# Two of sixteen row groups turned by VectorE in 32 by 32 blocks in a recommendation tower

## The chip, the cores and the metric

One core of a Trainium2 chip runs the kernel. The metric is the device time of one execution in microseconds (us): 108.54 as the median of three runs (108.33 to 108.56).

## The reference

A batch of 512 samples goes through a tower of a recommendation model. For each sample 26 table rows of 128 numbers are looked up (`e`), the dense features join them as a 27th, all pairs of the 27 are multiplied, and three layers follow:

```python
e = jnp.stack([tbl_0[ids[:, 0]], ..., tbl_25[ids[:, 25]]], axis=1)
combined = jnp.concatenate([dense[:, None, :], e], axis=1)      # 512 x 27 x 128
inter = jnp.einsum('bfd,bgd->bfg', combined, combined)          # one 27 x 27 product per sample
z = jnp.concatenate([dense, inter[:, iu0, iu1]], axis=1)        # the 351 pairs above the diagonal
h = jnp.concatenate([z, dense], axis=1)                         # 607 columns
h = jnp.maximum(h @ W_top1 + b_top1, 0.0)                       # 512
h = jnp.maximum(h @ W_top2 + b_top2, 0.0)                       # 256
y = h @ W_top3                                                  # 1
```

## The kernel before

The batch is worked in four tiles (t = 0 to 3) of 128 samples. All features end in `feat`, 128 partitions (the 128 numbers of a row) by sample by 28 slots (27 features and a spare one).

Ten small tables are not gathered: TensorE multiplies them by one-hot columns for the whole batch (`hot_products`, L262 and L263), which fills about the first half of the span. VectorE and ScalarE make the one-hot columns meanwhile. The other 16 tables are gathered by GpSimd, one indirect DMA for each table and tile (L231), 64 in all, in the order of the tiles. Four tables make a group (t, g); each group has a semaphore `gathered[t][g]`.

A gathered row lies along a partition, one partition per sample, and has to be turned. `turn_rows` (L266 to L276) waits for the group's gathers and for a free half of the PSUM buffer `rows_ps`, and turns the four tables by four TensorE transposes (L275). `keep_rows` on ScalarE (L438 to L444) copies the four from PSUM into `feat` and raises `feat_ready`.

Then, for each tile:

- `gram_products` (L278): 256 small matrix products (L291) in two halves of 128; the first half waits for all groups of the tile.
- `pack` on VectorE (L515): two transposes out of PSUM (L521) and two copies (L531), which lay the 351 pairs side by side.
- `turn_pairs` on TensorE (L297): three transposes (L302), after `packed`. `keep_pairs` on VectorE (L536) copies the result to SBUF (L538).
- `layer1` (L321): four column blocks m of one product with the dense features (L318) and three with the pairs (L327). The relu of the even blocks is on ScalarE (L450), that of the odd ones on VectorE (`relu1_odd`, L540, L543).
- `layer2` (L340), its relus (L456, L550), `layer3` (L347).

The tiles overlap: while tile t's Gram products run, the layers of tile t - 1 run between the halves. Every engine has its own program, so the order on each is as written, and semaphores tie the engines. Where the groups are turned is set by lists. `FIRST_FILL` and `MID_FILL` place eight groups before or inside tile 0's Gram products. `FILL[t]` has three lists: the turns before the pairs of tile t are turned, those after layer 3 of tile t - 1, and those inside layer 1 of tile t. The loop on TensorE (L376 to L388):

```python
for t in range(1, TILES):
    layer1(t - 1, 0, with_dense=t > 1)
    layer1(t - 1, 1, with_dense=t > 1)
    turn_rows(FILL[t - 1][2])
    gram_products(t, *GRAM_BLOCKS[0])
    layer1(t - 1, 2)
    layer1(t - 1, 3)
    gram_products(t, *GRAM_BLOCKS[1])
    layer2(t - 1)
    turn_rows(FILL[t][0])
    turn_pairs(t)
    layer3(t - 1)
    turn_rows(FILL[t][1])
```

On VectorE the loop body is `relu1_odd(t - 1)`, `pack(t)`, `relu2_odd(t - 1)`, `keep_pairs(t)`.

## Time and profile before

| | |
|---|---|
| median of three runs | 108.54 us |
| profiled execution | 108.05 us, its span 106.2 us |
| TensorE products busy | 100.9 us (95%) |
| VectorE busy | 63.9 us (60%) |
| ScalarE busy | 58.5 us (55%) |
| GpSimd busy | 64.5 us (61%) |

The span runs from the first to the last instruction in the trace; the rest of an execution's time lies around it. Engines are PE (TensorE), PEld (its weight loads), DVE (VectorE), ACT (ScalarE), POOL (GpSimd) and SP (SyncE). Times in rows are microseconds from the start of the span. A line such as L275 is a line of the kernel before. In a timeline, neighbouring instructions of one line are merged into a row: the first figure is the start of the first, the second reaches to the end of the last, and in square brackets is the idle time before and what ended it.

### The profile page before, as it was taken

What the parts mean: (1) busy time and instruction counts of PE and PEld (TensorE: products, weight loads), DVE (VectorE), ACT (ScalarE), POOL (GpSimd) and SP (SyncE); (2) the same over time, 40 slices, a digit from 0 to 9 for tenths busy, and PEclk for the clock granted to TensorE, in tenths of its full rate; (3) what the DMA queues carried; (4) which work ended last, traced back from release to release, by engine and by line L of the source; (5) the groups of instructions that cost most, each with busy time, mean ns of one, the idle gap of its engine ahead of it and who ended that gap; (6) DMA issues with size and microseconds to landing.
All of it is one profiled execution on the core that took longest, in us unless ns stands there. A gap on an engine that the chain in (4) does not pass through costs nothing.

```text
span 106.2 us, 3580 instructions
## 1 busy us (share of the span) xinstructions
PE 100.9 (95%) x1537; PEld 81.3 (77%) x1537; DVE 63.9 (60%) x196; ACT 58.5 (55%) x86; POOL 64.5 (61%) x71
## 2 busy tenths in 40 slices
PE   4999999999999999999999699999999999999992
PEld 4996557756686888686867589889889889996990
DVE  4098999999999999999970062117211541056111
ACT  4066598999999999999906221012811156102120
POOL 2777777777777777777777777777777730000000
DMA  1599999476773899722212121222212210000000
GB/s 27 162 391 351 399 388 366 104 280 168 203 275 63 323 330 231 216 49 62 49 49 56 49 56 49 56 69 54 60 51 56 56 49 0 6 6 6 0 0 1
DMA packets 6350, 13.73 MB, mean 129 GB/s; under 512 B 1886, under 2 KB 3038, under 8 KB 6334
## 3 DMA queue, kind: packets, MB, share of 16 engines
q1 hardware_dynamic: 4286, 9.30, 25.9%
q0 software_dynamic: 2048, 4.20, 14.9%
q8 instruction: 12, 0.20, 0.8%
q14 instruction: 4, 0.03, 0.1%
HBM read 13.49 MB, written 0.00 MB: 127 GB/s over the span
## 4 chain that ended last, share of the span: by engine, by line
PE 93%; issue 2%; DVE 2%; POOL 1%; ACT 0%; POOLq 0%
PE work_ps L262 23%; PE work_ps L263 20%; PE gram_ps L291 12%; PE work_ps L327 10%; PE work_ps L340 7%; PE rows_ps L275 7%; PE work_ps L353 6%; PE work_ps L318 4%; PE work_ps L302 2%; PE work_ps L347 2%; DVE gram L521 1%; DVE pairs L531 1%; PE rows_ps L242 0%; DVE h L550 0%; POOL ident L224 0%
## 5 line engine op out<-in xcount | busy, mean ns | idle before, releaser
L231 POOL DMA_INDIRECT rows<-tbl,ids_sb x64 | 63.7, 996 | 20.7 <-issue 19.2
L511 DVE TENSOR_SCALAR hot<-hot_ids_sb,row_no 128x512 fp32r<-128x512 int16 x73 | 36.2, 499 | 3.0 <-DMA hot_ids_sb<-hot_ids 3.0
L262 PE MATMUL work_ps<-hot,table_hi 128*128 128x512 f32 x73 | 31.9, 436 | 0.0
L263 PE MATMUL work_ps<-hot,table_lo 128*128 128x512 f32 x73 | 28.8, 394 | 0.0
L501 DVE TENSOR_TENSOR table_lo<-table,table_hi 128x128 fp32r<-128x128 f32 (+1 forms) x83 | 23.2, 289 | 0.4 <-ACT table_hi L402 0.4
L262 PEld LDWEIGHTS work_ps<-hot,table_hi 128*128 128x128 f32 x73 | 13.7, 187 | 10.5 <-DVE hot L511 7.8
L402 ACT CAST table_hi<-table 128x1280 fp32r<-128x1280 f32 (+2 forms) x11 | 11.7, 1064 | 6.5 <-DMA table<-tbl 6.5
L263 PEld LDWEIGHTS work_ps<-hot,table_lo 128*128 128x128 f32 x73 | 13.8, 189 | 1.4
L543 DVE TENSOR_SCALAR h<-work_ps,b_sb 128x128 f32<-128x128 f32 x8 | 2.8, 351 | 19.8 <-PE work_ps L327 19.8
L291 PE MATMUL gram_ps<-feat 128*32 128x26 f32 x1024 | 12.9, 194 | 1.5 <-issue 1.0
L443 ACT COPY feat<-rows_ps 128x512 f32<-128x512 f32 x16 | 10.9, 716 | 6.0 <-PE rows_ps L275 6.0
L291 PEld LDWEIGHTS gram_ps<-feat 128*32 128x32 f32 x1024 | 10.8, 109 | 3.8 <-issue 2.5
L327 PE MATMUL work_ps<-pairs_t,w1p 117*128 117x128 f32 x96 | 13.3, 276 | 0.0
L413 ACT ACTIVATE distance<-hot_ids_sb,minus_row_no 128x512 f32<-128x512 int16 x17 | 12.3, 723 | 0.2
L327 PEld LDWEIGHTS work_ps<-pairs_t,w1p 117*128 117x128 f32 x96 | 11.9, 191 | 0.1
L521 DVE STREAM_TRANSPOSE gram<-gram_ps 128x416 f32<-128x416 f32 x8 | 4.9, 617 | 10.8 <-PE gram_ps L291 10.7
L450 ACT ACTIVATE h<-work_ps,b_sb 128x128 f32<-128x128 f32 x8 | 2.9, 367 | 14.9 <-PE work_ps L327 14.8
L419 ACT ACTIVATE act_hot<-distance 128x512 fp32r<-128x512 f32 x17 | 10.8, 633 | 0.5
L353 PE MATMUL work_ps<-ident 128*128 128x128 f32 x45 | 8.0, 352 | 1.5 <-POOL ident L224 1.5
L275 PE MATMUL rows_ps<-ident,rows 128*128 128x128 f32 x64 | 9.3, 277 | 0.0
L434 ACT COPY feat<-work_ps 128x1024 f32<-128x1024 f32 (+2 forms) x6 | 7.6, 1292 | 2.7 <-PE work_ps L263 2.7
L353 PEld LDWEIGHTS work_ps<-ident 128*128 128x128 f32 x45 | 7.5, 190 | 1.5 <-POOL ident L224 1.5
(35 smaller groups left out, 77.0 us busy)
## 6 DMA issues: line engine op xcount, KB each, us to landing
table<-tbl SPq DMA_DIRECT2D x5, 640.0 KB, 4.3
table<-tbl SPq DMA_DIRECT2D x4, 512.0 KB, 8.7
rows<-tbl,ids_sb POOLq DMA_INDIRECT x64, 3.4
hot_ids_sb<-hot_ids SPq DMA_DIRECT2D x1, 768.0 KB, 10.8
w1p<-w_pairs SPq DMA_DIRECT2D x1, 702.0 KB
table<-tbl SPq DMA_DIRECT2D x2, 256.0 KB, 4.6
w1d<-w_dense SPq DMA_DIRECT2D x1, 512.0 KB
w_sb<-w SPq DMA_DIRECT2D x1, 512.0 KB, 8.8
```

The lines of the kernel that those rows point to most:

```text
L231: nc.gpsimd.indirect_dma_start(rows[:, t, c - GATHER0, :], None, tables[f - 1], bass.IndirectOffsetOnAxis(ap=ids_sb[:, t, f - 1:f], axis=0 ...
L262: nc.tensor.matmul(hot_ps[:, q % 4, :], table_hi[:, q % HI_RING, k, :], moving, start=k == 0, stop=False)
L263: nc.tensor.matmul(hot_ps[:, q % 4, :], table_lo[:, q % LO_RING, k, :], moving, start=False, stop=k == chunks(q) - 1).then_inc(hot_used, 1)
L275: last = nc.tensor.transpose(rows_ps[:, n % 2, s, :], rows[:, t, c - GATHER0, :], ident[:, :])
L291: last = nc.tensor.matmul(gram_ps[32 * j:32 * j + STAT, i, 0:MOVING], flat_feat[:, b * SLOTS:b * SLOTS + STAT], feat[:, b, 0:MOVING], star ...
L327: last = nc.tensor.matmul(h1_ps[m], w1p[:, n, m * P:(m + 1) * P], pairs_t[:, n, :], start=False, stop=n == PAIR_TILES - 1)
L353: nc.tensor.transpose(out_ps[:, n % 4, :], ident[:, :], ident[:, :])
L402: nc.scalar.copy(table_hi[:, q % HI_RING, first:end, :], table[:, q % TABLE_RING, first:end, :]).then_inc(hi_ready, 1)
L413: nc.scalar.activation(distance[:, :], hot_ids_sb[:, q, :], ACT.Abs, bias=minus_row_no[:, counts.index(chunks(q)), k:k + 1]).then_inc(dist ...
L443: nc.scalar.copy(feat[:, t * P:(t + 1) * P, c0:c0 + k], rows_ps[:, n % 2, 0:k, :].rearrange("d s b -> d b s")).then_inc(feat_ready, 1)
L501: nc.vector.tensor_tensor(table_lo[:, q % LO_RING, first:end, :], table[:, q % TABLE_RING, first:end, :], table_hi[:, q % HI_RING, first:e ...
L511: nc.vector.tensor_scalar(hot[:, n % HOT_RING, :], hot_ids_sb[:, q, :], row_no[:, counts.index(chunks(q)), k:k + 1], None, ALU.is_equal).t ...
```

## The change

Groups (2, 2) and (3, 0) leave TensorE's lists and go to VectorE, which turns each sample block of 32 by four transposes of 32 partitions by 4 slots by 32 numbers, from `rows` straight to `feat`. A group is 16 such instructions. `VECTOR_FILL` places them: sample blocks 0 and 1 before `relu1_odd`, block 2 after its first relu, block 3 after its second. Group (3, 3) moves to a third list of tile 2, and that list is now worked between the first two column blocks of layer 1.

```diff
--- before.py
+++ after.py
@@ -35,7 +35,15 @@
 
 
 MID_FILL = [(1, 3)]
-FILL = [([(2, 0)], [], []), ([(2, 1), (2, 2)], [(2, 3)], []), ([(3, 0), (3, 1)], [(3, 2), (3, 3)], []), ([], [], [])]
+FILL = [([(2, 0)], [], []), ([(2, 1)], [(2, 3)], []), ([(3, 1)], [(3, 2)], [(3, 3)]), ([], [], [])]
+
+
+
+VECTOR_FILL = [([((2, 2), (0, 1))], [((2, 2), (2,))], [((2, 2), (3,))]),
+               ([((3, 0), (0, 1))], [((3, 0), (2,))], [((3, 0), (3,))]), ([], [], []), ([], [], [])]
+VECTOR_GROUPS = sorted({group for places in VECTOR_FILL for place in places for group, _ in place})
+BLOCK = 32
+TURNED = [(t, g) for t in range(TILES) for g in range(NG) if (t, g) not in VECTOR_GROUPS]
 
 
 
@@ -139,7 +147,7 @@
         distance_ready, act_hot_ready = sem("distance_ready"), sem("act_hot_ready")
         dense_turned, dense_t_ready, hot_feat_ready = sem("dense_turned"), sem("dense_t_ready"), sem("hot_feat_ready")
         w1x_ready = sem("w1x_ready")
-        rows_turned, feat_ready = sem("rows_turned"), sem("feat_ready")
+        rows_turned, feat_ready, vector_feat_ready = sem("rows_turned"), sem("feat_ready"), sem("vector_feat_ready")
         gram_done, half_ready, gram_ready = sem("gram_done"), sem("half_ready"), sem("gram_ready")
         packed = sem("packed")
         pairs_turned, pairs_ready = sem("pairs_turned"), sem("pairs_ready")
@@ -265,7 +273,7 @@
 
             def turn_rows(groups):
                 for t, g in groups:
-                    n = t * NG + g
+                    n = TURNED.index((t, g))
                     pe.wait_ge(gathered[t][g], 16 * len(GROUPS[g]))
                     if n == 0:
                         pe.wait_ge(hot_feat_ready, 1)
@@ -277,7 +285,9 @@
 
             def gram_products(t, first, end):
                 if first == 0:
-                    pe.wait_ge(feat_ready, (t + 1) * NG)
+                    pe.wait_ge(feat_ready, sum(u <= t for u, _ in TURNED))
+                    if any(u == t for u, _ in VECTOR_GROUPS):
+                        pe.wait_ge(vector_feat_ready, P // BLOCK * sum(u <= t for u, _ in VECTOR_GROUPS))
                     if t == 0:
                         pe.wait_ge(hot_feat_ready, 1 + (NQ + 1) // 2)
                         pe.wait_ge(spare_zero, 1)
@@ -375,8 +385,8 @@
             turn_rows(FILL[0][1])
             for t in range(1, TILES):
                 layer1(t - 1, 0, with_dense=t > 1)
+                turn_rows(FILL[t - 1][2])
                 layer1(t - 1, 1, with_dense=t > 1)
-                turn_rows(FILL[t - 1][2])
                 gram_products(t, *GRAM_BLOCKS[0])
                 layer1(t - 1, 2)
                 layer1(t - 1, 3)
@@ -437,7 +447,7 @@
 
             def keep_rows(groups):
                 for t, g in groups:
-                    n = t * NG + g
+                    n = TURNED.index((t, g))
                     act.wait_ge(rows_turned, n + 1)
                     c0, k = GROUPS[g][0], len(GROUPS[g])
                     nc.scalar.copy(feat[:, t * P:(t + 1) * P, c0:c0 + k],
@@ -537,11 +547,25 @@
                 dve.wait_ge(pairs_turned, t + 1)
                 nc.vector.tensor_copy(pairs_t[:, :, :], turn_ps[0:PAIR_ROWS, 0:PAIR_TILES, :]).then_inc(pairs_ready, 1)
 
+            def turn_blocks(place):
+                for (t, g), sample_blocks in place:
+                    c0, k = GROUPS[g][0], len(GROUPS[g])
+                    if sample_blocks[0] == 0:
+                        dve.wait_ge(gathered[t][g], 16 * k)
+                    for a in sample_blocks:
+                        for d0 in range(0, DIM, BLOCK):
+                            b0 = t * P + a * BLOCK
+                            last = nc.vector.transpose(
+                                feat[d0:d0 + BLOCK, b0:b0 + BLOCK, c0:c0 + k].rearrange("d b s -> d s b"),
+                                rows[a * BLOCK:(a + 1) * BLOCK, t, c0 - GATHER0:c0 - GATHER0 + k, d0:d0 + BLOCK])
+                        last.then_inc(vector_feat_ready, 1)
+
             def relu1_odd(t):
                 for m in range(1, H1C, 2):
                     dve.wait_ge(h1_done, H1C * t + m + 1)
                     nc.vector.tensor_scalar(h1[:, m, :], h1_ps[m], b1_sb[:, m:m + 1], 0.0, ALU.add, ALU.max
                                             ).then_inc(h1_odd, 1)
+                    turn_blocks(VECTOR_FILL[t][1 + m // 2])
 
             def relu2_odd(t):
                 if t == 0:
@@ -573,6 +597,7 @@
             pack(0)
             keep_pairs(0)
             for t in range(1, TILES):
+                turn_blocks(VECTOR_FILL[t - 1][0])
                 relu1_odd(t - 1)
                 pack(t)
                 relu2_odd(t - 1)
```

On VectorE, the loop for t = 1 between the first `keep_pairs` (L538, now L548) and the pack of tile 1 (L521, now L531). Before:

```order
L538 COPY pairs_t<-work_ps 117x384 [waits pairs_turned]
L543 TENSOR_SCALAR h<-work_ps,b_sb 128x128 [waits h1_done] x2
L521 STREAM_TRANSPOSE gram<-gram_ps 128x13x32 [waits gram_done]
L521 STREAM_TRANSPOSE gram<-gram_ps 128x13x32 [waits half_ready]
L531 COPY pairs<-gram 128x169 [waits pairs_turned,gram_ready]
```

Now:

```order
L548 COPY pairs_t<-work_ps 117x384 [waits pairs_turned]
L558 STREAM_TRANSPOSE feat<-rows 32x4x32 [waits gathered_2_2]
L558 STREAM_TRANSPOSE feat<-rows 32x4x32 x7
L566 TENSOR_SCALAR h<-work_ps,b_sb 128x128 [waits h1_done]
L558 STREAM_TRANSPOSE feat<-rows 32x4x32 x4
L566 TENSOR_SCALAR h<-work_ps,b_sb 128x128 [waits h1_done]
L558 STREAM_TRANSPOSE feat<-rows 32x4x32 x4
L531 STREAM_TRANSPOSE gram<-gram_ps 128x13x32 [waits gram_done]
L531 STREAM_TRANSPOSE gram<-gram_ps 128x13x32 [waits half_ready]
L541 COPY pairs<-gram 128x169 [waits pairs_turned,gram_ready]
```

Sixteen block turns of group (2, 2) now stand in front of the pack, around the two relus; group (3, 0) stands likewise in the loop for t = 2, 16 more.

On TensorE, the turns between layer 2 of tile 1 (L340) and the last layer (L347). Before:

```order
L340 MATMUL work_ps<-h,w_sb 128x128 x4
L275 MATMUL rows_ps<-ident,rows 128x128 [waits feat_ready,gathered_3_0]
L275 MATMUL rows_ps<-ident,rows 128x128 x3
L275 MATMUL rows_ps<-ident,rows 128x128 [waits feat_ready,gathered_3_1]
L275 MATMUL rows_ps<-ident,rows 128x128 x3
L302 MATMUL work_ps<-ident,pairs 117x128 [waits pairs_ready,packed]
L302 MATMUL work_ps<-ident,pairs 117x128 x2
L347 MATMUL work_ps<-h,w_sb 1x128 [waits h2_even]
```

Now (L350 is layer 2, L283 a row turn, L312 the turn of pairs, L357 the last layer):

```order
L350 MATMUL work_ps<-h,w_sb 128x128 x4
L283 MATMUL rows_ps<-ident,rows 128x128 [waits feat_ready,gathered_3_1]
L283 MATMUL rows_ps<-ident,rows 128x128 x3
L312 MATMUL work_ps<-ident,pairs 117x128 [waits pairs_ready,packed]
L312 MATMUL work_ps<-ident,pairs 117x128 x2
L357 MATMUL work_ps<-h,w_sb 1x128 [waits h2_even]
```

The four turns of group (3, 0) are gone from before the turn of pairs. In the stage of tile 1 those of group (2, 2) are gone in the same way.

On TensorE, from there to the Gram products of tile 3 (L291). Before:

```order
L275 MATMUL rows_ps<-ident,rows 128x128 [waits feat_ready,gathered_3_2]
L275 MATMUL rows_ps<-ident,rows 128x128 x3
L275 MATMUL rows_ps<-ident,rows 128x128 [waits feat_ready,gathered_3_3]
L275 MATMUL rows_ps<-ident,rows 128x128 x3
L318 MATMUL work_ps<-dense_t,w1x 128x128 [waits h2_odd]
L327 MATMUL work_ps<-pairs_t,w1p 128x128 [waits pairs_ready]
L327 MATMUL work_ps<-pairs_t,w1p 128x128 x2
L318 MATMUL work_ps<-dense_t,w1x 128x128 [waits h1_odd]
L327 MATMUL work_ps<-pairs_t,w1p 128x128 x3
L291 MATMUL gram_ps<-feat 32x26 [waits gram_ready,feat_ready]
```

Now (L328 and L337 are layer 1, L301 the Gram products):

```order
L283 MATMUL rows_ps<-ident,rows 128x128 [waits feat_ready,gathered_3_2]
L283 MATMUL rows_ps<-ident,rows 128x128 x3
L328 MATMUL work_ps<-dense_t,w1x 128x128 [waits h2_odd]
L337 MATMUL work_ps<-pairs_t,w1p 128x128 [waits pairs_ready]
L337 MATMUL work_ps<-pairs_t,w1p 128x128 x2
L283 MATMUL rows_ps<-ident,rows 128x128 [waits feat_ready,gathered_3_3]
L283 MATMUL rows_ps<-ident,rows 128x128 x3
L328 MATMUL work_ps<-dense_t,w1x 128x128 [waits h1_odd]
L337 MATMUL work_ps<-pairs_t,w1p 128x128 x3
L301 MATMUL gram_ps<-feat 32x26 [waits gram_ready,vector_feat_ready,feat_ready]
```

Group (3, 3) has moved behind the first column block of layer 1, and the Gram products wait for VectorE as well.

## Rows read from the trace of the kernel before

**Rows 1.** The page: busy us (share) xinstructions by engine; the chain by engine.
```profile
PE 100.9 (95%) x1537; PEld 81.3 (77%) x1537; DVE 63.9 (60%) x196; ACT 58.5 (55%) x86; POOL 64.5 (61%) x71
...
PE 93%; issue 2%; DVE 2%; POOL 1%; ACT 0%; POOLq 0%
```

**Rows 2.** Timeline of TensorE, tiles 1 and 2: start us, us, instruction group.
```profile
73.55 1.04 PE L275 MATMUL rows_ps<-ident,rows 128*128 128x128 f32 x8
74.42 0.49 PE L302 MATMUL work_ps<-ident,pairs 128*117 128x128 f32 x3
...
85.09 1.04 PE L275 MATMUL rows_ps<-ident,rows 128*128 128x128 f32 x8
85.96 0.49 PE L302 MATMUL work_ps<-ident,pairs 128*117 128x128 f32 x3
...
86.91 1.16 PE L275 MATMUL rows_ps<-ident,rows 128*128 128x128 f32 x8
87.91 0.39 PE L318 MATMUL work_ps<-dense_t,w1x 128*128 128x128 f32 x2
...
88.80 0.39 PE L318 MATMUL work_ps<-dense_t,w1x 128*128 128x128 f32 x2
...
89.79 1.29 PE L291 MATMUL gram_ps<-feat 128*32 128x26 f32 x128
```

**Rows 3.** Timeline of VectorE, from the pack of tile 0 to that of tile 2.
```profile
62.83 0.58 DVE L531 COPY pairs<-gram 128x169 f32<-128x169 f32 x2
64.08 0.56 DVE L538 COPY pairs_t<-work_ps 117x384 f32<-117x384 f32 x1 [0.68 <-PE work_ps L302]
...
70.02 0.35 DVE L543 TENSOR_SCALAR h<-work_ps,b_sb 128x128 f32<-128x128 f32 x1 [3.33 <-PE work_ps L327]
72.08 1.27 DVE L521 STREAM_TRANSPOSE gram<-gram_ps 128x416 f32<-128x416 f32 x2 [1.71 <-PE gram_ps L291]
73.38 0.58 DVE L531 COPY pairs<-gram 128x169 f32<-128x169 f32 x2
...
74.95 0.56 DVE L538 COPY pairs_t<-work_ps 117x384 f32<-117x384 f32 x1 [0.73 <-PE work_ps L302]
...
83.34 1.27 DVE L521 STREAM_TRANSPOSE gram<-gram_ps 128x416 f32<-128x416 f32 x2 [1.44 <-PE gram_ps L291]
84.65 0.58 DVE L531 COPY pairs<-gram 128x169 f32<-128x169 f32 x2
```

**Rows 4.** Timeline of TensorE: turns of pairs that waited, tiles 0 and 3.
```profile
63.46 0.59 PE L302 MATMUL work_ps<-ident,pairs 128*117 128x128 f32 x3
...
96.47 0.37 PE L302 MATMUL work_ps<-ident,pairs 128*117 128x128 f32 x1
97.05 0.38 PE L302 MATMUL work_ps<-ident,pairs 128*117 128x128 f32 x2 [0.22 <-issue]
```

**Rows 5.** Timeline of VectorE, early part.
```profile
2.06 0.48 DVE L559 MEMSET feat<- 128x512 f32 x1 [0.49 <-issue]
...
7.72 0.28 DVE L501 TENSOR_TENSOR table_lo<-table,table_hi 128x128 fp32r<-128x128 f32 x1
...
9.52 0.68 DVE L501 TENSOR_TENSOR table_lo<-table,table_hi 128x128 fp32r<-128x128 f32 x3
```

**Rows 6.** Busy time of the gather line on GpSimd in two stretches: us, busy (count), clock, DMA.
```profile
2.94:54.88 51.94, 40.05 (x39) 1.00 0.70 227
54.88:84.92 30.04, 22.73 (x24) 1.00 0.23 56
```

**Rows 7.** Timeline of GpSimd: the last gather.
```profile
84.92 0.94 POOL L231 DMA_INDIRECT rows<-tbl,ids_sb  x1 [0.30 <-issue]
```

**Rows 8.** Gathers from issue to landing: from 50 to 90 us, and the last.
```profile
DMA to landing us min/median/max: 2.4/2.6/3.5
...
DMA to landing us min/median/max: 2.5/2.5/2.5
```

**Rows 9.** The page, costliest groups: the copy of turned rows on ScalarE.
```profile
L443 ACT COPY feat<-rows_ps 128x512 f32<-128x512 f32 x16 | 10.9, 716 | 6.0 <-PE rows_ps L275 6.0
```

## Prediction

> **What bounds the kernel now.** I read the page's busy shares first, then the chain of waits that ended last: TensorE is busy for 95% of the span and the chain runs on it for 93% [rows 1]. So a microsecond off TensorE's own instructions is worth a microsecond, as long as nothing else becomes late in the same stage. VectorE is busy for 60%, but that is an average: most of it lies in the first half, where it makes the one-hot columns. The change touches the four-tile pipeline after that, so the next views are the timelines of TensorE and VectorE over that pipeline.
>
> On TensorE [rows 2] a stage ends with the second layer, then the row turns of the first fill list, then the turn of the packed pairs (L302), the last layer, the turns of the second fill list, and layer 1 of that tile. The turns stand where TensorE would otherwise wait for VectorE: after the Gram products VectorE packs (two transposes, two copies), and only then may L302 start. In tile 1 the pack's last copy ends at 73.38 + 0.58 = 73.96 [rows 3], L302 starts at 74.42 [rows 2]. In tile 2 it ends at 84.65 + 0.58 = 85.23, L302 starts at 85.96. The turns overfill the wait, by 0.46 and 0.73 us. That surplus is what a removal can gain there. VectorE's long waits are elsewhere: 1.71 us before the pack of tile 1 and 1.44 before that of tile 2, and 3.33 us between the two relus of a tile [rows 3].
>
> **What TensorE gains.** Eight turns take from 73.55 to 74.42, and from 85.09 to 85.96: 0.87 us, 0.109 each [rows 2]. The change removes four from each of these two places, 0.44 us each.
>
> Tile 1: four turns from 73.55 end their slot at 73.99. The pack is not done before 73.96, and a semaphore takes about 0.05 to reach TensorE: in tile 0 the copies end at 62.83 + 0.58 = 63.41 [rows 3] and L302 starts at 63.46 [rows 4]. So L302 starts at 74.01 instead of 74.42, 0.41 earlier, but now it really waits. A start that waited is dearer by the rows. Three turns of pairs take 0.49 without a wait [rows 2], 0.59 with one in tile 0, and in tile 3 the second follows the first by 0.58 (96.47 to 97.05) instead of 0.11 [rows 4]. So the price lies between 0.10 and 0.47. I take 0.10, tile 0's, since the trace puts the pause of tile 3 down to issue and not to the pack. Gain: 0.41 - 0.10 = 0.31.
>
> Tile 2: everything comes 0.31 earlier, the pack too (85.23 - 0.31 + 0.05 = 84.97). Four turns from 84.78 end at 85.22, so L302 finds the pack ready with 0.25 to spare and the whole 0.44 is gained. Sum 0.75.
>
> The other move takes group (3, 3) from the second fill list of tile 2 to a place between layer 1's first and second column block. The second list covers the copy of the turned pairs: 0.56 us on VectorE [rows 3], against the last layer, until 86.91 and so 0.46 us behind the turn of pairs (85.96 + 0.49), and 0.44 of the four turns left. It is still covered. At the old place the last two groups take 1.16 us against 1.04 for eight turns elsewhere [rows 2], 0.12 more, about 0.06 for each group that stops for its semaphore. The last gather is issued at 84.92 [rows 7] and lands 2.5 us later, at 87.4 [rows 8]; by engine order the second group could begin at 86.91 + 0.06 + 0.44 = 87.4. TensorE and the last gather meet here almost to the tenth. After the change group (3, 3) comes at 86.91 - 0.75 + 0.06 + 0.44 + 0.89 (one column block, 87.91 to 88.80) = 87.55, 0.15 after the landing: it need not stop, and its 0.06 go. Sum 0.81.
>
> What this move puts late: ScalarE must still copy group (3, 3) before tile 3's Gram products. The four turns end at 87.55 + 0.33 + 0.27 = 88.15 and the copy takes 0.72 [rows 9], so the features stand at about 88.9; TensorE would come to the Gram products at 89.79 - 0.81 = 88.98. Covered by under 0.1; I take 0, and 0.1 as the other end. Its relu of the first column block comes ahead of this copy and is done while the four turns run, if it takes what VectorE's of the same size takes, 0.35.
>
> **What VectorE pays.** Two groups of 16 block turns each, 32 partitions by 128 elements, read from and written to SBUF. Each group is laid out as 8 after the pairs copy, 4 after the first relu, 4 after the second. The trace has no such instruction. From below: the subtractions of 128x128 follow one another by (0.68 - 0.28)/2 = 0.20 us [rows 5]. From above: VectorE's own transposes of 416 columns from PSUM, two in 1.27, 0.63 each [rows 3]; by columns that would again be 0.20. The writes go out at a stride of 28 elements; the memset with that stride wrote 512 in 0.48 us [rows 5], so a stride costs nothing. I take 0.20, and keep 0.63.
>
> The room: in tile 1 from the end of the pairs copy, 64.64, to the pack at 72.08, less two relus of 0.35, 6.74 us for 16, which is 0.42 each; the last four alone have 1.71, or 0.43 each. In tile 2 from 75.51 to 83.34, less 0.70, 7.13, or 0.45; the last four have 1.44 plus the 0.25 spare, 0.42 each [rows 3]. So at 0.20, and up to twice that, all 32 are hidden and cost 0. Behind the new wait for a gather on VectorE stand the two relus and the pack, for which TensorE waits. For group (3, 0) that is no danger: gathers come 30.04/24 = 1.25 us apart [rows 6], so its last, twelve before the end, is issued at 69.9 and lands by 73.4 even at the slowest 3.5 us [rows 8], while VectorE comes there at 75.2. TensorE's new wait before the Gram products is met over 5 us ahead.
>
> **Sum.** The profiled execution took 108.05 (span 106.2 and 1.85 around it). Less 0.81 it is 107.24. The median of the runs, 108.54, is 0.49 above the profiled one, so I predict 107.73 there, rounded to 107.75.
>
> **Rivals.**
> *The stop at the pack costs what it cost in tile 3.* Then tile 1 gains 0.41 - 0.47, nothing, and with the copy late by 0.1 the sum is 0.34 to 0.44: 108.1 to 108.2. For it: the row is of the same line and the same kind of wait. Against it: tile 0's row, with the same wait, has 0.10.
>
> *The gathers slip.* The last one lands within 0.15 of when it is needed. While VectorE was full of one-hot work, 39 gathers took 51.94 us, 1.33 apart; afterwards 1.25 [rows 6]. If the block turns slow GpSimd as the one-hot work may have done, 32 x 0.20 = 6.4 us touch five gathers, 5 x 0.08 = 0.4 us: the landing moves to 87.8, TensorE loses 0.3 of the gain, 108.05. Against it: the second stretch holds VectorE's packs and copies, and its 24 issues are as short as 22.73/24 = 0.95 all the same. The Trainium skill (SBUF — State Buffer, SBUF: two separate sides) says that a VectorE instruction in a mode with two ports locks GpSimd out, so that the descriptors of its gathers are written late. By that rule, if the block turns ran in such a mode, this is the rival that holds; the trace's slower gathers beside the one-hot work agree with it, and no row shows the mode of a transpose.
>
> *VectorE overruns (the slower side).* If a block turn costs the 0.63 of the trace's transposes, a tile needs 16 x 0.63 + 0.70 = 10.8 us where it has 7.44 and 7.83. The pack comes 3.3 us late in tile 1 and 3.0 in tile 2, less its 0.25 spare, and the relus that layer 2 needs are late with it: about 6.1 lost, 0.8 gained, 113.8. It decides from about 0.46 per block turn, where 16 x 0.04 and 16 x 0.01 have eaten the gain. Against it: the length by columns, and the trace's 0.20 for 128.
>
> *It does nothing.* The turns removed were only filling a wait: then L302 would not move. Against it the 0.46 and 0.73 of surplus.
>
> **How the numbers follow.** Forecast 0.60 (107.5 to 108.0, by the spread of the runs and the 0.1 ends); the stop 0.13; the gathers 0.10; the overrun 0.06; nothing, or a stall in instruction issue that moves to another place, 0.11, split as 0.07 same, 0.02 each side. Differences below 0.2% (0.22 us) can't be told from none; of the stop and the gathers I count 0.03 into that. Faster 0.82, same 0.10, slower 0.08. The range runs from the gain without any stop (0.93 and 0.2 for the spread: 107.4) to the stop and the gathers with the same spread: 107.35 to 108.35.
>
> **What the profile after would show.** TensorE: L302 of tile 1 about 0.4 earlier and directly behind the pack's last copy; four turns before it in tiles 1 and 2; four turns between two column blocks of tile 2's layer 1, not waiting for a gather; the Gram products of tile 3 at about 89.0. VectorE: 32 transposes of 32x128 about 0.2 apart, and still idle time before both packs. GpSimd: the last gather still issued at 84.9. I am wrong if VectorE has no idle time before a pack, if the last gather lands after 87.6, or if block turns are over 0.42 us apart.

## The result and the profile after

The changed kernel takes 107.78 us (median of 20 runs, 106.55 to 108.42), the kernel before 108.51 in 20 runs beside them (107.37 to 110.34). The ratio is 0.9916, with a 95% interval of 0.9889 to 0.9943: 0.62 to 1.20 us gained. 107.75 was predicted. Ratios here leave out disturbed runs, so a median can stand a little off its ratio.

The page of the kernel after, against [rows 1]: busy us by engine, then the group of the new instruction (xcount, busy us, mean ns, idle before).

```profile
PE 99.7 (94%) x1529; PEld 79.7 (75%) x1529; DVE 76.7 (72%) x228; ACT 57.4 (54%) x84; POOL 64.0 (60%) x71
...
L558 DVE STREAM_TRANSPOSE feat<-rows 32x128 f32<-32x128 f32 x32 | 13.1, 408 | 0.5
```

TensorE has eight products fewer and VectorE 32 instructions more, 0.408 us long where 0.20 was taken. They fill VectorE up to the packs. Its timeline after, against [rows 3]:

```profile
65.10 3.36 DVE L558 STREAM_TRANSPOSE feat<-rows 32x128 f32<-32x128 f32 x8
...
71.00 1.69 DVE L558 STREAM_TRANSPOSE feat<-rows 32x128 f32<-32x128 f32 x4
72.71 1.27 DVE L531 STREAM_TRANSPOSE gram<-gram_ps 128x416 f32<-128x416 f32 x2
74.01 0.58 DVE L541 COPY pairs<-gram 128x169 f32<-128x169 f32 x2
...
82.42 1.69 DVE L558 STREAM_TRANSPOSE feat<-rows 32x128 f32<-32x128 f32 x4
84.14 1.27 DVE L531 STREAM_TRANSPOSE gram<-gram_ps 128x416 f32<-128x416 f32 x2
85.44 0.58 DVE L541 COPY pairs<-gram 128x169 f32<-128x169 f32 x2
...
95.90 0.58 DVE L541 COPY pairs<-gram 128x169 f32<-128x169 f32 x2
```

Eight block turns take 3.36 us, so they start (3.36 - 0.41)/7 = 0.42 apart. Before both packs no idle time stands in brackets: 71.00 + 1.69 = 72.69 and 82.42 + 1.69 = 84.11 are directly followed by the packs at 72.71 and 84.14. Before, 1.71 and 1.44 us were free there.

TensorE's timeline after, against [rows 2, 4] (L350 is layer 2, L312 the turn of pairs, L357 the last layer):

```profile
56.41 1.77 PE L301 MATMUL gram_ps<-feat 128*32 128x26 f32 x128
...
61.28 0.50 PE L301 MATMUL gram_ps<-feat 128*32 128x26 f32 x35 [1.05 <-issue]
...
66.78 1.82 PE L301 MATMUL gram_ps<-feat 128*32 128x26 f32 x128
...
72.26 2.05 PE L350 MATMUL work_ps<-h,w_sb 128*128 128x128 f32 x16
74.15 0.60 PE L283 MATMUL rows_ps<-ident,rows 128*128 128x128 f32 x4
74.65 0.59 PE L312 MATMUL work_ps<-ident,pairs 128*117 128x128 f32 x3
75.16 0.60 PE L357 MATMUL work_ps<-h,w_sb 128*1 128x128 f32 x4
...
83.70 1.95 PE L350 MATMUL work_ps<-h,w_sb 128*128 128x128 f32 x16
...
86.07 0.59 PE L312 MATMUL work_ps<-ident,pairs 128*117 128x128 f32 x3
86.58 0.60 PE L357 MATMUL work_ps<-h,w_sb 128*1 128x128 f32 x4
...
88.50 0.60 PE L283 MATMUL rows_ps<-ident,rows 128*128 128x128 f32 x4
...
89.92 1.29 PE L301 MATMUL gram_ps<-feat 128*32 128x26 f32 x128
...
96.53 0.59 PE L312 MATMUL work_ps<-ident,pairs 128*117 128x128 f32 x3
97.05 0.60 PE L357 MATMUL work_ps<-h,w_sb 128*1 128x128 f32 x4
```

And the rows of the kernel before that are needed beside [rows 2] (its L340 is layer 2, L347 the last layer):

```profile
60.75 0.50 PE L291 MATMUL gram_ps<-feat 128*32 128x26 f32 x35 [0.97 <-issue]
...
66.23 1.77 PE L291 MATMUL gram_ps<-feat 128*32 128x26 f32 x128
...
71.66 2.05 PE L340 MATMUL work_ps<-h,w_sb 128*128 128x128 f32 x16
...
74.84 0.60 PE L347 MATMUL work_ps<-h,w_sb 128*1 128x128 f32 x4
...
83.20 2.05 PE L340 MATMUL work_ps<-h,w_sb 128*128 128x128 f32 x16
...
86.38 0.60 PE L347 MATMUL work_ps<-h,w_sb 128*1 128x128 f32 x4
...
97.36 0.60 PE L347 MATMUL work_ps<-h,w_sb 128*1 128x128 f32 x4
```

In both tiles L312 now starts 0.05 to 0.06 us behind the pack's last copy (74.59 and 86.02): it waits for the pack, in tile 2 as well. From layer 2 to the last layer it was 74.84 - 71.66 = 3.18 and is 75.16 - 72.26 = 2.90 in tile 1; in tile 2 3.18 and 2.88. That is 0.28 and 0.30 gained. The same distance is 3.18 or 3.19 in all eleven stages with eight turns, in the profiles of six kernels, and 2.72 to 2.92 in the twelve with four where the pack is not late. From there to tile 3's Gram products it was 89.79 - 86.38 = 3.41 and is 3.34: 0.07 for the moved group.

The two spans differ by only 0.31 (106.2 and 105.9), and a reader who compares them without more takes the gain for a third of what the runs show. The first stage, between the Gram products of tile 0 and tile 1, took 66.23 - 56.40 = 9.83 before and 10.37 after, with the same instructions on TensorE. Outside this stage the profiles differ by 0.85. Whether these 0.54 belong to the change stays open. Before's profiled execution lay 0.49 under the median of its runs, as the prediction said, and after's (107.77) lies on its own. But four more profiles with the kernel before's instructions there have 9.34, 10.04, 10.36 and 10.49, so 9.83 is not an unusually quick one, and three more with the changed kernel's have 10.40, 10.41 and 10.49.

The gathers did not slip. GpSimd's timeline after, against [rows 6, 7]:

```profile
55.61 0.94 POOL L239 DMA_INDIRECT rows<-tbl,ids_sb  x1 [0.30 <-issue]
...
84.32 0.95 POOL L239 DMA_INDIRECT rows<-tbl,ids_sb  x1 [0.30 <-issue]
```

Twenty-three steps of (84.32 - 55.61)/23 = 1.25 us, as before, through all of VectorE's 32 block turns.

### The profile page after: what moved, and what is told of

It reads as the page before. It is cut to its first block, busy times and chain, and to the rows that moved or that the text cites. A ratio compares the mean times of both kernels' runs of the same rounds, so it can differ in the third digit from the quotient of the medians.

```text
span 105.9 us, 3592 instructions
## 1 busy us (share of the span) xinstructions
PE 99.7 (94%) x1529; PEld 79.7 (75%) x1529; DVE 76.7 (72%) x228; ACT 57.4 (54%) x84; POOL 64.0 (60%) x71
## 4 chain that ended last, share of the span: by engine, by line
PE 84%; DMA 6%; DVE 3%; issue 2%; SPq 2%; ACT 1%
PE work_ps L270 21%; PE work_ps L271 18%; PE gram_ps L301 12%; PE work_ps L337 10%; PE work_ps L350 7%; DMA table<-tbl 6%; PE rows_ps L283 6%; PE work_ps L328 4%; PE work_ps L312 2%; PE work_ps L357 2%; DVE gram L531 1%; ACT table_hi L412 1%; SPq L202 1%; SPq L191 1%; PE work_ps L363 1%
## 5 line engine op out<-in xcount | busy, mean ns | idle before, releaser
L521 DVE TENSOR_SCALAR hot<-hot_ids_sb,row_no 128x512 fp32r<-128x512 int16 x73 | 36.4, 500 | 2.6 <-DMA hot_ids_sb<-hot_ids 2.6
L301 PE MATMUL gram_ps<-feat 128*32 128x26 f32 x1024 | 13.2, 194 | 1.6 <-issue 1.1
L301 PEld LDWEIGHTS gram_ps<-feat 128*32 128x32 f32 x1024 | 11.1, 109 | 4.0 <-issue 2.7
L453 ACT COPY feat<-rows_ps 128x512 f32<-128x512 f32 x14 | 10.0, 722 | 6.6 <-PE rows_ps L283 6.5
L558 DVE STREAM_TRANSPOSE feat<-rows 32x128 f32<-32x128 f32 x32 | 13.1, 408 | 0.5
L337 PE MATMUL work_ps<-pairs_t,w1p 117*128 117x128 f32 x96 | 13.3, 276 | 0.0
L337 PEld LDWEIGHTS work_ps<-pairs_t,w1p 117*128 117x128 f32 x96 | 11.9, 191 | 0.1
L531 DVE STREAM_TRANSPOSE gram<-gram_ps 128x416 f32<-128x416 f32 x8 | 4.9, 616 | 8.2 <-PE gram_ps L301 8.0
L283 PE MATMUL rows_ps<-ident,rows 128*128 128x128 f32 x56 | 8.4, 276 | 0.0
L363 PE MATMUL work_ps<-ident 128*128 128x128 f32 x45 | 6.8, 315 | 1.5 <-POOL ident L232 1.5
```

What stands on the lines that cost most here:

```text
L283: last = nc.tensor.transpose(rows_ps[:, n % 2, s, :], rows[:, t, c - GATHER0, :], ident[:, :])
L301: last = nc.tensor.matmul(gram_ps[32 * j:32 * j + STAT, i, 0:MOVING], flat_feat[:, b * SLOTS:b * SLOTS + STAT], feat[:, b, 0:MOVING], star ...
L337: last = nc.tensor.matmul(h1_ps[m], w1p[:, n, m * P:(m + 1) * P], pairs_t[:, n, :], start=False, stop=n == PAIR_TILES - 1)
L521: nc.vector.tensor_scalar(hot[:, n % HOT_RING, :], hot_ids_sb[:, q, :], row_no[:, counts.index(chunks(q)), k:k + 1], None, ALU.is_equal).t ...
L558: last = nc.vector.transpose(feat[d0:d0 + BLOCK, b0:b0 + BLOCK, c0:c0 + k].rearrange("d b s -> d s b"), rows[a * BLOCK:(a + 1) * BLOCK, t, ...
```

## The experiments

### Without the block turns

The slots of the two groups are zeroed at the start; the products with them are left out.

```diff
                     for a in sample_blocks:
-                        for d0 in range(0, DIM, BLOCK):
...
-                        last.then_inc(vector_feat_ready, 1)
+                        pass
...
+            for t, g in VECTOR_GROUPS:
...
+                last = nc.vector.memset(feat[:, t * P:(t + 1) * P, c0:c0 + k], 0.0)
+            last.then_inc(vector_feat_ready, 2 * (P // BLOCK))
```

> The changed kernel without its 32 block turns: the two groups' slots in the features are set to zero early, while VectorE waits for its first ids, so these products are left out. My theory: the gain is the eight turns off TensorE, and VectorE's turns at 0.42 cost back only what the pack of tile 2 was late. Then the pack of tile 1 comes 0.03 earlier and that of tile 2 0.30 earlier, and TensorE's stop before the turn of pairs in tile 2 (0.15 and a dearer start of 0.10) goes: 0.2 to 0.3 us faster than the changed kernel, ratio to before 0.988 to 0.991. Rival (VectorE's turns cost most of what TensorE gained): 0.6 us or more faster than the changed kernel, ratio 0.986 or less. Rival (the gain came from elsewhere): VectorE's turns are no matter, ratio as measured, 0.992.

Measured: ratio to before 0.9905 (0.9865 to 0.9945), the changed kernel's within the interval. So 13 us of VectorE work cost nothing that can be measured, though the interval leaves room for some 0.4 us. Its TensorE and VectorE timelines:

```profile
72.46 2.05 PE L350 MATMUL work_ps<-h,w_sb 128*128 128x128 f32 x16
...
74.81 0.59 PE L312 MATMUL work_ps<-ident,pairs 128*117 128x128 f32 x3
...
83.70 2.05 PE L350 MATMUL work_ps<-h,w_sb 128*128 128x128 f32 x16
...
86.05 0.58 PE L312 MATMUL work_ps<-ident,pairs 128*117 128x128 f32 x3
```

```profile
72.88 1.27 DVE L531 STREAM_TRANSPOSE gram<-gram_ps 128x416 f32<-128x416 f32 x2 [1.71 <-PE gram_ps L301]
...
84.11 1.27 DVE L531 STREAM_TRANSPOSE gram<-gram_ps 128x416 f32<-128x416 f32 x2 [1.71 <-PE gram_ps L301]
```

VectorE has 1.71 us to spare again, yet L312 comes 2.35 us behind layer 2 in both tiles, against 2.39 and 2.37 after. What L312 waits for is not a late VectorE but the pack itself, which starts 0.42 and 0.41 behind layer 2 here, when the Gram products are done; in the changed kernel 0.45 and 0.44. VectorE's fullness costs 0.03 us a tile.

### The block turns beside TensorE's own

The kernel before, with the same 32 turns into a buffer that is no longer read.

```diff
+                            nc.vector.transpose(
+                                spare[d0:d0 + BLOCK, c0:c0 + k, a * BLOCK:(a + 1) * BLOCK],
+                                rows[a * BLOCK:(a + 1) * BLOCK, t, c0 - GATHER0:c0 - GATHER0 + k, d0:d0 + BLOCK])
```

> The kernel before with the 32 block turns added on VectorE at the places of the change, into a dead buffer; TensorE still turns all groups. My theory: VectorE is full up to both packs (0.42 each), the packs come 0.0 to 0.4 late, and the eight turns that TensorE still does before the turn of pairs cover that (surplus 0.46 and 0.73): same time as before, ratio 0.998 to 1.003. Rival 'contention' (the block turns slow gathers or TensorE's reads of the features): the gathers over 1.30 apart between 64 and 84 us, the last one lands after 87.8, and the time is 0.4 or more longer, ratio 1.004 or more.

Measured: 1.0002 (0.9958 to 1.0046). The last gather on GpSimd's timeline:

```profile
84.85 0.94 POOL L234 DMA_INDIRECT rows<-tbl,ids_sb  x1 [0.30 <-issue]
```

It is issued at 84.85 (before: 84.92 [rows 7]), the issues no longer than before and 1.25 apart: the rival of the slipping gathers falls. The Trainium skill (SBUF — State Buffer, SBUF: two separate sides) would have a VectorE instruction in a two-port mode lock GpSimd out; by that rule these turns run in no such mode, since no row here shows a gather slowed by them.

### Four more block turns behind the second relu

```diff
                         last.then_inc(vector_feat_ready, 1)
+                    if sample_blocks == (3,):
...
+                        for d0 in range(0, DIM, BLOCK):
+                            nc.vector.transpose(spare[d0:d0 + BLOCK, c0:c0 + k, 0:BLOCK],
+                                                rows[3 * BLOCK:, t, c0 - GATHER0:c0 - GATHER0 + k, d0:d0 + BLOCK])
```

> The changed kernel, but sample block 3 of each of the two groups is turned a second time into a dead buffer, 4 more block turns behind the second relu of tile 1 and of tile 2. My theory: VectorE had no time left before the two packs, so each pack comes 4 x 0.42 = 1.7 us later and TensorE waits that long in both tiles: about 3.3 us longer than the changed kernel, near 111, ratio to before about 1.022. Rival (the 0.42 was stretched because VectorE had time, there is a reserve): under 1 us longer than the changed kernel.

Measured: 1.0193 (1.0115 to 1.0272), 0.0277 above the changed kernel or 3.0 us. Its TensorE timeline:

```profile
76.70 0.59 PE L312 MATMUL work_ps<-ident,pairs 128*117 128x128 f32 x3 [1.34 <-DVE pairs L541]
...
89.71 0.59 PE L312 MATMUL work_ps<-ident,pairs 128*117 128x128 f32 x3 [1.59 <-DVE pairs L541]
```

TensorE now stands 1.34 and 1.59 for the pack, 2.93 in all: four turns of 0.42 are 1.68 a tile, nearly uncovered. The overrun that the prediction had as its slower side is a true mechanism, and the change stands at its edge: the two tiles have no turn to spare.

### What a block turn is made of

Eight turns of each form behind the last relu, where other engines are idle. Five of the eight forms are shown: 32x128 at destination stride 28, each into another block of 32 partitions; the same dense; dense within one block (which changes once); 32x416 dense; 32x416 at stride 28.

```diff
+            forms(4, first=0)
+            forms(4)
+            forms(4, cross=False)
...
+            forms(13)
+            forms(13, first=12)
```

> The kernel before, with eight sets of eight transposes added at the end of VectorE's program, into a dead buffer, when all other engines are done. Sets in order: (1) 32 partitions by 128 elements to a stride of 28, the form of the change; (2) the same to dense rows; (3) dense, and staying on one block of 32 partitions; (4) 128 partitions by 128, dense; (5) and (6) 32 by 256, dense and strided; (7) and (8) 32 by 416, dense and strided. In the changed kernel they were 0.42 us apart, not 0.20. Theory 'contention' (GpSimd's gathers or TensorE's reads stretch them): all 128-element sets about 0.20 apart here, set 1 too. Theory 'stride': set 1 at 0.42, sets 2 to 4 at 0.20, and strided sets longer by an amount that grows with length. Theory 'crossing' (moving to other partitions costs): sets 1 and 2 at 0.42, sets 3 and 4 at 0.20. Theory 'fixed' (a transpose has a start-up of some 0.28 that the next one does not overlap): all four 128-element sets at 0.42, 256 at 0.55, 416 at 0.65 to 0.72, strided or not. The time itself is longer by the added work and tells nothing.

Measured, in that order, on VectorE's timeline:

```profile
103.82 3.29 DVE L612 STREAM_TRANSPOSE table<-rows 32x128 f32<-32x128 f32 x8
107.12 2.51 DVE L612 STREAM_TRANSPOSE table<-rows 32x128 f32<-32x128 f32 x8
109.65 1.77 DVE L612 STREAM_TRANSPOSE table<-rows 32x128 f32<-32x128 f32 x8
...
121.72 4.91 DVE L612 STREAM_TRANSPOSE table<-rows 32x416 f32<-32x416 f32 x8
126.64 7.44 DVE L612 STREAM_TRANSPOSE table<-rows 32x416 f32<-32x416 f32 x8
```

With their mean lengths of 0.399, 0.302, 0.268, 0.602 and 0.919 us, the turns start 0.413, 0.315, 0.215, 0.615 and 0.932 apart. The 0.41 are there without gathers and TensorE, so they are the turn's own. From 128 to 416 columns the dense form grows by 0.300/288 = 1.04 ns a column, the strided by 0.519/288 = 1.80 ns; both leave (0.413 - 128 x 0.00180 = 0.183, 0.315 - 0.133 = 0.182) the same start-up of 0.18 us. The forms of 256 columns, not shown, fit (0.443 dense, 0.644 strided). Most of the start-up goes when the turns stay in one block: there they start 0.19 apart.

### When the start-up overlaps

Another set: turns from one block to one block at stride 28; the same from a changing source block; 128x128 in place at stride 28 and at stride 2; plain copies at stride 28 and dense.

```diff
+            for n in range(8):
+                to, part = turn(cell(n), 4 * (n // 4), n % 4)
+                nc.vector.transpose(to[64:96], part[0:32])
+            for n in range(8):
+                to, part = turn(cell(n), 0, n // 4)
+                a = n % 4
+                nc.vector.transpose(to[32:64], part[a * BLOCK:(a + 1) * BLOCK])
...
```

> Again the kernel before with sets added at the end of VectorE's program, while the other engines are done. In the first such run a block turn took 0.41 to a stride of 28 and 0.31 to dense rows when each went to another block of 32 partitions than the one before, and 0.19 when it went to the same. Sets: (1) eight strided turns from one block of partitions to one other block; (2) eight strided turns from changing blocks to one block (the change's loops, exchanged); (3) eight of 128 partitions, each block in its place, stride 28; (4) four of 128 partitions, stride 2; (5) eight plain copies of 128 x 128 to stride 28; (6) four plain copies, dense. Theory: two prices add, 0.12 for a new destination and 0.10 for the stride. Then (1), (2) and (3) are 0.29 apart, (4) too, and (5) no longer than (6), since the memset with that stride was at full speed. Rival: a new source costs as well as a new destination, then (2) is 0.41. Rival: the stride of 28 is the price and not any stride: (4) at 0.19. Rival: every strided write of VectorE costs: (5) longer than (6) by 0.10.

Measured, in that order, on VectorE's timeline:

```profile
105.34 2.02 DVE L602 STREAM_TRANSPOSE table<-rows 32x128 f32<-32x128 f32 x8
107.37 3.30 DVE L606 STREAM_TRANSPOSE table<-rows 32x128 f32<-32x128 f32 x8
110.68 2.04 DVE L609 STREAM_TRANSPOSE table<-rows 128x128 f32<-128x128 f32 x8
112.56 0.85 DVE L612 STREAM_TRANSPOSE table<-rows 128x128 f32<-128x128 f32 x4
113.33 1.20 DVE L615 COPY table<-rows 128x128 f32<-128x128 f32 x8
114.37 0.63 DVE L618 COPY table<-rows 128x128 f32<-128x128 f32 x4
```

The starts are 0.23, 0.41, 0.24, 0.19, 0.13 and 0.13 apart. The stride costs a transpose 0.04 at 128 columns when turns overlap, and a copy nothing. A changing source block with one destination block is as dear as the reverse: the start-up is exposed whenever either side changes its block of 32 partitions. The Trainium skill (VectorE: DVE Perf Modes, The DRAIN you can't avoid) has the next VectorE operation start only when the pipe of the one before is empty, and adds: "A next op that is not held starts earlier". The second row agrees with the first half (0.41 apart, 0.40 long), the first row with the second (0.23 apart, 0.38 long).

### The loops exchanged

Destination block outside, sample block inside, which by the theory of that time should have let turns overlap.

```diff
-                for (t, g), sample_blocks in place:
+                for (t, g), quarters in place:
...
-                    for a in sample_blocks:
-                        for d0 in range(0, DIM, BLOCK):
+                    for d0 in (q * BLOCK for q in quarters):
+                        for a in range(P // BLOCK):
```

> The changed kernel with the two loops of a group's block turns exchanged, so that four turns in a row go to the same 32 partitions (the first run of forms had 0.12 less for that). Theory: the turns are 0.29 to 0.33 apart instead of 0.42, VectorE gets 1 us or more of idle time before the packs of tiles 1 and 2, and the time is that of the changed kernel (0.991 to 0.993), since the packs were not late. Rival: VectorE's turns held the packs up and the gain grows: ratio 0.989 or less.

Measured: 0.9916 (0.9872 to 0.9959), mean length 0.410, starts 0.42 apart. The time is as expected, the turns are not: the source block now changes instead, as in the set above. No order of these 16 turns keeps both sides, since each goes from a block of its own to a block of its own.

### The move of group (3, 3) alone

The edit is shown against the changed kernel.

```diff
-FILL = [([(2, 0)], [], []), ([(2, 1)], [(2, 3)], []), ([(3, 1)], [(3, 2)], [(3, 3)]), ([], [], [])]
+FILL = [([(2, 0)], [], []), ([(2, 1), (2, 2)], [(2, 3)], []), ([(3, 0), (3, 1)], [(3, 2)], [(3, 3)]), ([], [], [])]
...
+VECTOR_FILL = [([], [], []), ([], [], []), ([], [], []), ([], [], [])]
```

> The kernel before with only the move of group (3, 3) to between the column blocks of layer 1; TensorE turns all sixteen groups, VectorE none. My theory: the move gives back only the stop for the last gather, 0.06: ratio 0.997 to 1.002. Rival (the move is the gain, since TensorE waits for the last gather in most executions): ratio 0.992 to 0.995.

Measured: 0.9982 (0.9936 to 1.0028). The 0.06 forecast for it is too small to be seen so, and the interval alone leaves room for 0.69. The trace says where the change's gain is not: the turn of pairs still starts 2.76 us behind layer 2 in both tiles (72.21 to 74.97, 83.56 to 86.32), as before (71.66 to 74.42, 83.20 to 85.96).

### The same relief without VectorE

Groups (2, 1) and (2, 2) take the place of eight transposes that only fill tile 0's wait; nothing goes to VectorE.

```diff
-FILL = [([(2, 0)], [], []), ([(2, 1)], [(2, 3)], []), ([(3, 1)], [(3, 2)], [(3, 3)]), ([], [], [])]
+FILL = [([(2, 0), (2, 1)], [(2, 2)], []), ([(2, 3)], [], []), ([(3, 0), (3, 1)], [(3, 2), (3, 3)], []), ([], [], [])]
...
-WARM_UP, WARM_PACK, WARM_PAIRS = 28, 10, 7
+WARM_UP, WARM_PACK, WARM_PAIRS = 28, 6, 3
```

> No turns on VectorE: TensorE turns all groups, but (2, 1) and (2, 2) in place of eight dummy transposes in tile 0 and (2, 3) before tile 1's turn of pairs; tiles 2 and 3 as in the kernel before. Theory: tile 1's stage loses eight turns without VectorE: the first list falls from two groups to one and the second from one to none, 0.3 and 0.5 us, so 0.7 to 0.8 less than before, ratio 0.992 to 0.994, about as much as the change gains with VectorE's 32 turns. Rival: without dummy transposes and with ScalarE's copies in tile 0 the stage of tile 0 gets longer by as much: ratio 0.998 or more.

Measured: 0.9961 (0.993 to 0.9991), about half of the changed kernel's gain and less than expected; the two intervals overlap. Layer 2 starts at 72.32 and 83.41, L302 at 74.66 and 86.17: 2.34 in tile 1, where four turns are gone, and 2.76 in tile 2, where eight stayed, exactly before's. The gain goes with the turns taken out of each place. From tile 1's Gram products to tile 2's its profile is 0.70 shorter than before's (10.81 and 11.51), while the first stage is 0.65 longer (10.48), within that stage's spread; so whether the turns put into tile 0 were free is not shown.

### A third group for VectorE

Group (1, 3) too, in VectorE's idle time before the first pack.

```diff
-MID_FILL = [(1, 3)]
+MID_FILL = []
...
+VECTOR_FIRST = [((1, 3), (0, 1, 2))]
...
+            turn_blocks(VECTOR_FIRST)
             pack(0)
```

> The changed kernel with a third group, (1, 3), on VectorE: sample blocks 0 to 2 in the 6.4 us in which VectorE is idle before the pack of tile 0, and the others pushed on by four block turns, the last four behind the pairs copy of tile 2. TensorE loses four turns between the halves of tile 0's Gram products. My theory: 12 x 0.42 = 5.0 us fit before the pack of tile 0, TensorE gains 0.4 to 0.6 more: ratio to before 0.985 to 0.988. Rival: the pause of about 1 us in the second half of tile 0's Gram products, which no engine causes by a semaphore, ends at the same moment whenever TensorE comes to it, and swallows the gain: ratio 0.991 to 0.993, with a longer pause.

Measured: 0.9926 (0.9885 to 0.9968), no further gain. Tile 1's Gram products start at 66.51 (after: 66.78), but then:

```profile
74.67 0.59 PE L313 MATMUL work_ps<-ident,pairs 128*117 128x128 f32 x3 [0.18 <-DVE pairs L542]
```

Layer 2 starts at 72.00, so that is 2.67 behind it instead of 2.39: the 0.27 are given back in the wait for the pack. That pack begins at 72.74, after VectorE has idled 0.34 for the Gram products, so it is their signal that came late, not VectorE. A pack as late, 0.73 behind layer 2, stands in tile 1 of the profile of *What a block turn is made of*, whose program is the kernel before's there, so the lateness need not come from the edit.

### Tile 1's second list emptied

```diff
-FILL = [([(2, 0)], [], []), ([(2, 1)], [(2, 3)], []), ([(3, 1)], [(3, 2)], [(3, 3)]), ([], [], [])]
+FILL = [([(2, 0)], [(2, 1)], []), ([(2, 3)], [], []), ([(3, 1)], [(3, 2)], [(3, 3)]), ([], [], [])]
...
-WARM_UP, WARM_PACK, WARM_PAIRS = 28, 10, 7
+WARM_UP, WARM_PACK, WARM_PAIRS = 28, 10, 3
```

> The changed kernel with one step more: TensorE turns (2, 1) in place of four of the seven dummy transposes behind tile 0's turn of pairs, and (2, 3) takes its place before tile 1's turn of pairs, so nothing is turned behind layer 3 of tile 0 any more. Tile 0's Gram products are untouched. Theory: the four turns of (2, 3) and their start, 75.69 to 76.18 in the changed kernel's trace, go from TensorE's path: 0.4 to 0.5 us less than the changed kernel, ratio to before 0.986 to 0.989. Rival: the copy of the turned pairs, 0.56 on VectorE, is no longer covered and takes their place as a wait: under 0.2 less, ratio 0.990 to 0.993.

Measured: 0.9929 (0.989 to 0.9968), the changed kernel's gain and no more; the expectation missed. The four turns did leave their place: from the last layer to tile 2's Gram products it is 2.51 instead of 2.90.

```profile
74.60 0.59 PE L312 MATMUL work_ps<-ident,pairs 128*117 128x128 f32 x3 [0.19 <-DVE pairs L541]
...
85.81 0.59 PE L312 MATMUL work_ps<-ident,pairs 128*117 128x128 f32 x3 [0.16 <-DVE pairs L541]
```

Again L312 comes later, 2.68 and 2.62 behind layer 2 (71.92 and 83.19), and again VectorE had idled 0.34 for the Gram products before each pack. Why these are late against layer 2 in some profiles stays open.

### Three changes together, twice

Groups (1, 3) and (3, 0) on VectorE; (2, 1) and (2, 2) in place of the fillers.

```diff
+MID_FILL = []
+FILL = [([(2, 0), (2, 1)], [(2, 2)], []), ([(2, 3)], [], []), ([(3, 1)], [(3, 2)], [(3, 3)]), ([], [], [])]
...
+VECTOR_FIRST = [((1, 3), (0, 1, 2, 3))]
...
+WARM_UP, WARM_PACK, WARM_PAIRS = 28, 6, 3
...
+            turn_blocks(VECTOR_FIRST)
```

> A version meant to beat both: VectorE turns (1, 3) before the pack of tile 0, where it is idle, and (3, 0) as in the change; TensorE turns (2, 1) and (2, 2) in place of eight of the seventeen dummy transposes with which it waits for VectorE in tile 0, and (2, 3) before the turn of pairs of tile 1. So the stage of tile 1 has no turns left that nothing hides. Theory: against the changed kernel TensorE saves the four turns of (2, 3) with their start, 0.5, and of the four turns of (1, 3) 0.35, as with three groups: 0.8 less, ratio to before 0.983 to 0.986. Rival: the freed time turns into a wait for the pairs copy of tile 1, or into longer pauses in instruction issue: ratio as the changed kernel, 0.991 to 0.993.

Measured: 0.9955 (0.9918 to 0.9992), no better than the changed kernel where better was expected. Its windows (busy us of PE, PEld, DVE, ACT and POOL, then the granted clock, DMA share, GB/s):

```profile
59.00:62.00 3.00, 1.06 (x76) 0.84 (x76) 2.89 (x8) 0.00 (x0) 2.15 (x3) 0.90 0.21 53
62.00:65.00 3.00, 2.94 (x42) 2.88 (x42) 1.81 (x5) 1.08 (x2) 2.33 (x3) 0.50 0.25 57
```

A pause in issue of 1.93 us stands in tile 0's Gram products, and behind it TensorE is granted half its clock (0.50: 1.2 instead of 2.4 GHz). A second profile was to tell an accident from a consequence:

> The version with (1, 3) and (3, 0) on VectorE and the turns of tile 2 spread over the dummy transposes, once more, for a second profile: in the first the pause in tile 0's Gram products was 1.93 us instead of 1.05, the granted clock fell to half for some slices behind it, and the time was 110.3. Theory: the long pause is not a fixed consequence of the edit: here it is 1.0, the clock stays at 1.00 and the span is 105.0 to 105.6. Rival: it is: pause and clock as in the first profile.

```profile
62.00:65.00 3.00, 3.00 (x19) 3.00 (x16) 1.81 (x4) 1.42 (x2) 2.39 (x3) 0.51 0.25 71
```

109.02 us in its one run, with a pause of 1.40 and the clock at half again. But the timed runs, each with its mean granted clock, show that the fall is no fixed consequence: nine of the fourteen have 1.00 and five have 0.969 or 0.984, against one of 23 of the kernel before beside them and none of the changed kernel's 20. With this edit the fall is more frequent; why is not shown. The nine runs at full clock have a median of 107.64 us, and the kernel with the loops exchanged, timed beside them, 107.65: without the fall this version gains no more than the changed kernel either.

## Why the prediction came out right

**Tile 1: 0.31 forecast, 0.28 found.** L312 starts 0.05 behind the pack and its stall costs 0.10: 0.51 to the last layer against 0.42 before. Tile 3 gave the reason against the rival of 0.47: after the change its L312 waits too (95.90 + 0.58 = 96.48, start 96.53) and its three turns take 0.59, without the gap of [rows 4]. That gap was issue, not the pack.

**Tile 2: 0.44 forecast, 0.30 found.** This term was mis-sized. It rested on a pack that starts 83.34 - 83.20 = 0.14 behind layer 2, which left "0.25 to spare". In the changed kernel it is 0.44, and 0.41 even without block turns, so L312 waits here as well and pays the stall: 2.37 instead of 2.76 - 0.44 = 2.32, and 0.10. The prediction took one row for a start that varies: with eight turns it is 0.12 in the profile of *When the start-up overlaps*, 0.41 with the move alone and 0.43 without VectorE.

**Group (3, 3): 0.06 forecast, 0.07 found,** in one pair of profiles; its turns start at 88.50 without a wait. The reason given for it holds, but the gain is no fixed one. Four other kernels leave the group at its old place. TensorE comes to that list at 87.12 to 88.20 in three of them, and from the last layer to tile 3's Gram products they take 3.34 too, without the move; in the fourth (*What a block turn is made of*) it comes at 86.23, stands 0.30 for the last gather and takes 3.86. So the move is worth nothing where TensorE comes late enough, and up to 0.5 us where it comes early. The cover of ScalarE's copy is as thin as forecast: the copy, 0.71 long from 89.14, ends 0.07 before the Gram products at 89.92.

```profile
89.14 0.71 ACT L453 COPY feat<-rows_ps 128x512 f32<-128x512 f32 x1
```

**The block turns: right in cost, wrong in length.** The step that failed is "I take 0.20". The bounds 0.20 and 0.63 held, but the value is 0.42. The subtractions that it was read from are 0.28 long and 0.20 apart: they all work on the same partitions, and each overlaps the next. The PSUM transposes are 0.62 long and 0.65 apart, and scaling them by columns to 0.20 took all of that for a cost by column, where dense turns of 416 and 128 columns are 0.615 and 0.315 apart. And the memset of [rows 5], read as "a stride costs nothing", is no transpose. The room worked out beside it, 0.42 a turn in tile 1, was met almost to the hundredth. "I am wrong if VectorE has no idle time before a pack" came true without the loss: filled is not late, and only the next four turns showed the price. The sign "over 0.42 us apart" was met by a hair: (1.69 - 0.41)/3 = 0.427 in the last four.

**The sum.** The three steps gave 0.28 + 0.30 + 0.07 = 0.65, against 0.81, and the lower end of the measured gain is 0.62. That the median came within 0.03 us of the forecast is therefore partly luck, for the profiles hold more that no step named. The gap in tile 3 is gone: from the turn of pairs to the last layer it was 97.36 - 96.47 = 0.89 before and is 97.05 - 96.53 = 0.52 after, 0.37 gained. This one goes with the fewer products: the distance is 0.89 or 0.90 in four of the five profiles with all of TensorE's 1537 products (0.63 in the fifth), and 0.51 or 0.52 in all nine with fewer. The other way, from tile 1's Gram products to tile 3's only 0.42 are gained (66.23 to 89.79, and 66.78 to 89.92), so other places there took 0.65 - 0.42 = 0.23 more, 0.17 of it in the first half of tile 2's Gram products (77.74 to 79.46 before, 78.06 to 79.95 after). These 1.72 and 1.89 lie within 1.68 to 1.96 of the other profiles, with the change and without it, so they can be chance. Of the rivals, the gathers are refuted, "it does nothing" too; the issue stall that moves was seen, in tile 3, where it is a gain.

## What to carry to other kernels

Work moved to an idle engine is free up to the moment at which its next consumer is released, so compute that room per instruction and then measure the instruction in the very pattern it will run in; here a factor of two in length met a margin of two. Once turns no longer overfill a wait, the wait itself decides, and taking out more work (a third group, another list) gained nothing here that could be measured. Before two spans are compared, look at the stages where both kernels run the same program: here 0.54 us of difference lay there, which one pair of profiles can't assign.

## What the runs showed of the hardware

A VectorE transpose of 32x128 costs 0.18 us of start-up and 1.80 ns a column at a destination stride of 28 elements, 1.04 dense; the start-up overlaps with the turn before only if neither source nor destination block changes. Stride 2 cost a transpose nothing (0.19 apart, as dense turns within one block), and stride 28 a copy nothing.

TensorE's issue pauses at fixed places of the program: in tile 0's Gram products every kernel here has one (0.97 before, 1.05 after, 0.63 to 1.93 elsewhere), whatever was moved around it. Others, such as the gap in tile 3 in the kernel before, are absent in the kernels with fewer TensorE products. Counted along TensorE's instructions in the trace, weight loads and waits included, every pause of more than 0.15 us that the profiles put down to issue, from 20 us on, stands at about the 962nd, 2242nd, 2753rd or 3009th; these lie 1280, 511 and 256 apart, and not every kernel pauses at each. The gap in tile 3 is at the 3009th. The change takes 18 instructions from ahead of it, so that the 3009th falls into layer 1 (98 us), where no pause is seen. What the engine waits for then no view shows.
